# Moving the squares of the keys into the first slot of the projection loop, and the lane behind them one slot ahead

### What is the reference?

```python
h = layernorm(x) * (1 + ca) + sa
q = silu(conv4(h @ Wq)); k = silu(conv4(h @ Wk)); v = silu(conv4(h @ Wv))   # 6 heads, DK 64, DV 128
beta = sigmoid(h @ Wb); g = -exp(A_log) * softplus(h @ Wa + dt_bias)
q, k = q * rsqrt(sum(q*q)) * dk**-0.5, k * rsqrt(sum(k*k))                 # l2norm over a head
o = gated_delta_rule(q, k, v, g, beta)                                     # recurrent over 1024 steps
o = o * rsqrt(mean(o*o) + EPS) * norm_weight * silu(h @ Wg)
x = x + ga * (o @ Wo)
h = layernorm(x) * (1 + cb) + sb
x = x + gb * ((silu(h @ w_gate) * (h @ w_up)) @ w_down)
```

### Which lines change?

`k_stage` is the generator at the head of lane 0. Its first step now holds the Silu of the keys of batch 3 and both squares of the second half, and the second yields with nothing of its own, so the step that held the second square is gone. In slot 0 alone, lane 0 is advanced ahead of the consumption of the projection, so that ScalarE's program has the Silu and the two squares before `conv_in` of slot 0. The sum, the transposes, and every later generator of the lane come one slot earlier in the list, and with them lane 1, which waits for them.

```diff
     def k_stage():
         step("k_silu", b=3)
+        step("k2_square", g=2)
+        step("k2_square", g=3)
         yield
-        step("k2_square", g=2)
-        yield
-        step("k2_square", g=3)
         yield
         k2_sum(1)
         yield
...
             i, t = ahead.pop(0)
             proj_of[b] = t
+            if slot == 0:
+                side(0)
             if tile >= 9:
                 put_out()
                 o = os_["n"] % 3
```

### What did one profiled run look like?

How to read it: one execution, slowest core, us unless ns; L and a number is a source line. 1 busy time by engine, 2 the same in 40 slices (tenths; PEclk the granted TensorE clock), 3 DMA queues, 4 the chain that set the end, 5 groups by cost and what they waited for, 6 DMA issues and landing times.

```text
span 1109.3 us, 18622 instructions
## 1 busy us (share of the span) xinstructions
PE 1050.8 (95%) x7356; PEld 848.2 (76%) x7356; DVE 626.1 (56%) x986; ACT 378.2 (34%) x691; POOL 212.3 (19%) x166
## 2 busy tenths in 40 slices
PE   4899999998898999999789999999999999999998
PEld 2686667777777888888667787888888888888886
DVE  3778355999875777788745433334343423425356
ACT  3567465454446333334344111221221211222110
POOL 0332200011014554454320000000000000004091
PEclk9999999999899999999989998999999999999999
DMA  6503236738529456775612000000010100001223
GB/s 197 177 31 114 72 66 169 210 95 201 96 66 225 88 130 139 173 175 130 214 39 77 1 1 29 29 29 28 1 58 1 58 1 29 29 1 67 77 77 114
DMA packets 153399, 97.35 MB, mean 88 GB/s; under 512 B 93536, under 2 KB 130656, under 8 KB 153184
## 3 DMA queue, kind: packets, MB, share of 16 engines
q1 hardware_dynamic: 153312, 96.16, 32.1%
HBM read 64.67 MB, written 31.46 MB: 87 GB/s over the span
## 4 chain that ended last, share of the span: by engine, by line
PE 77%; DVE 11%; issue 4%; ACT 3%; DMA 2%; SPq 2%; POOL 0%; DVEq 0%; ACTq 0%
PE ps L1204 73%; DVE t L1793 5%; PE ps L1212 3%; DVE t L1885 3%; ACT t L1521 3%; DVE t L1798 1%; PE ps L1404 1%; DMA t<-in_x 1%; SPq L1084 1%; DMA t<-scrA 1%; SPq L1141 1%; DVE t L1873 1%; DVE t L1803 0%; DMA t<-scrU 0%; DVE t L1985 0%
## 5 line engine op out<-in xcount | busy, mean ns | idle before, releaser
L1204 PE MATMUL ps<-t,t 128*128 128x512 f32 (+6 forms) x6488 | 996.3, 338 | 40.6 <-DMA t<-in_wmod 8.5
L1204 PEld LDWEIGHTS ps<-t,t 128*128 128x128 f32 (+4 forms) x6488 | 788.4, 166 | 223.9 <-issue 37.9
L1793 DVE TENSOR_TENSOR t<-ps,t 128x512 f32<-128x512 f32 (+4 forms) x306 | 208.2, 700 | 262.5 <-PE ps L1204 246.2
L1521 ACT ACTIVATE t<-t 128x512 fp32r<-128x512 f32 (+7 forms) x342 | 190.9, 578 | 330.1 <-DVE t L1793 204.3
L1793 DVE TENSOR_TENSOR t<-t,t 128x512 fp32r<-128x512 f32 (+16 forms) x209 | 163.5, 787 | 122.1 <-ACT t L1521 112.0
L1521 ACT ACTIVATE t<-ps 128x512 f32<-128x512 f32 (+5 forms) x202 | 108.9, 551 | 315.6 <-PE ps L1204 307.2
L2263 POOL TENSOR_TENSOR t<-t,t 128x512 f32<-128x512 f32 x16 | 22.3, 1391 | 384.5 <-DVE t L1793 382.3
L1885 DVE SCALAR_TENSOR_TENSOR t<-ps,t,t 128x511 f32<-128x511 f32 (+2 forms) x108 | 80.3, 747 | 8.9 <-ACT t L1521 6.1
L1212 PE MATMUL ps<-t,t 128*128 128x128 f32 (+1 forms) x388 | 58.7, 287 | 12.4 <-DVE t L1798 7.9
L1212 PEld LDWEIGHTS ps<-t,t 128*128 128x128 f32 (+1 forms) x388 | 45.1, 146 | 25.9 <-DVE t L1798 13.8
L1521 ACT ACTIVATE t<-ps,t 128x512 f32<-128x512 f32 (+2 forms) x96 | 56.8, 621 | 20.6 <-PE ps L1212 10.6
(11 more groups left out here) (49 smaller groups left out, 233.1 us busy)
## 6 DMA issues: line engine op xcount, KB each, us to landing
scrU<-t SPq DMA_DIRECT2D x60, 256.0 KB, 2.9
t<-in_wf SPq DMA_DIRECT2D x16, 768.0 KB, 4.2
t<-scrU SPq DMA_DIRECT2D x32, 288.0 KB, 4.9
t<-in_wmod SPq DMA_DIRECT2D x6, 1024.0 KB, 6.3
t<-scrU SPq DMA_DIRECT2D x32, 192.0 KB, 3.6
t<-in_W SPq DMA_DIRECT2D x19, 256.0 KB, 2.8
t<-in_x SPq DMA_DIRECT2D x16, 256.0 KB, 4.0
t<-in_x SPq DMA_DIRECT2D x32, 128.0 KB, 2.9
```

The lines of the kernel that those rows point to most:

```text
L1204: return e.matmul(o, l, r_, start=start, stop=stop, skip_group_check=True)
L1521: return e.activation(o, i, f, **kw)
L1793: return e.tensor_tensor(o, a, b, op)
```

### How long did it take before?

| what | value |
|---|---|
| median of 3 runs | 1113.64 us (1111.12 to 1114.5) |
| profiled execution, own time | 1111.12 us |
| its span | 1109.3 us |
| TensorE matmul busy | 1050.8 us (95%) |
| VectorE busy | 626.1 us (56%) |
| ScalarE busy | 378.2 us (34%) |
| GpSimd busy | 212.3 us (19%) |
| mean granted TensorE clock | 0.986 of full speed |

### Faster or slower?

Slower: a run takes 0.59% more time than it did.

| what | before | after |
|---|---|---|
| median | 1112.88 us (1111.12 to 1114.5, 4 runs) | 1118.95 us (1118.57 to 1121.43, 4 runs) |
| ratio to before | | 1.0059, 95% interval 1.0043 to 1.0076 |
| profiled span | 1109.3 us | 1117.8 us |

What follows compares the result with a forecast made beforehand. The prediction took TensorE to bound the kernel where the change acts. It summed +0.3 us for the bank, +0.3 for the merges and -0.5 for better places of waits to near 0: 1113.6 us, range 1108.5 to 1118.5.

Steps and rivals of the forecast that it cites:

- the lane shift: Everything behind the squares in the lane (inverse, merges) one slot earlier; an earlier end of the merges frees nothing.
- how late the conv pass would be: First conv pass, slot 0: three ScalarE operations of 1.48 us ahead of it make it begin about 4.4 us later.
- the PSUM bank: Conv pass's bank free at about 102.5 instead of 98.0 us, wanted by TensorE at about 103; cost 0 to 0.5 us.
- a low clock: Behind the first merge's wait, 0.85 then 0.83; strongest other way: wait and low clock go, 1108.5 us; faster 0.27.
- the wait of the first merge: TensorE wait of 3.54 us in 270 to 280: moves with its cause, most of it stays, give or take 1 us.
- the merges: They meet one conv slot more and one gate slot fewer with VectorE busy; +0.3 us.
- better places of waits: Slightly better places of the waits after the one-slot move; -0.5 us.

### Why was the prediction wrong?

**What was expected.** No measurable change, 1113.6 us, in a range from 1108.5 to 1118.5, with a chance of 0.23 for slower; measured were 1118.95 us, slower by 0.59% (0.43% to 0.76%).

**The main cause of the outcome.** The Silu and the two squares in front of the conv pass of slot 0 occupy ScalarE for 4.4 us (95.39 to 99.77). VectorE's queue is the three conv taps and, behind them, the copy of a row of the modulation. The taps wait for the conv pass, so the copy comes at 102.61 instead of 97.94, 4.2 us late once the 0.47 us that stood ahead of the change are taken off, although its own input is long there (in the kernel that puts the copy ahead of the taps it runs at 96.64), and TensorE needs the copy for the group of matmuls behind the current projection: it stood idle for 4.28 us and then ran 4.56 us at a granted clock of 0.50. Together that is about 6.6 us by the rows, 6.2 us by the position of a later slot, and 6.07 us between the medians. Three runs show it. With the Silu and the squares early but the lane left in its old slots the kernel took 1119.8 us (ratio 1.0062), with the same wait of 4.3 us. With the changed kernel's order on ScalarE and TensorE, but that one copy put ahead of the taps, it took 1114.4 us (ratio 1.0016). And with the lane shift alone, and nothing ahead of the conv pass, it took 1111.49 us (0.9995) and TensorE did not stand still there for more than 0.1 us.

**Right: how late the conv pass would be.** Foreseen were 4.4 us, from three ScalarE operations of 1.48; the pass began at 99.68 instead of 94.99, of which 0.47 us was already there ahead of the change, so 4.2 us. The PSUM bank that the pass and its taps read was foreseen free at 102.5; the taps ended at 102.69.

**Wrong: what hangs on the delay.** This is the step that failed. The forecast followed one consequence of the late conv pass only, the PSUM bank, found that TensorE would want it back at about 103 us, and put the term at 0 to 0.5 us. The bank was indeed no wait of TensorE. But VectorE took its instructions in program order, and behind the late taps stood a copy that TensorE needed at 99.16 us and got at 103.29. The trace before had it: the copy of 0.68 us at 97.94, directly behind the taps, done at 98.62, and the matmul that reads it at 98.77. TensorE's projection ahead of that matmul ended at 98.69, so it was already idle for 0.08 us, and the matmul came 0.15 us behind the end of the copy in both kernels. The slack of this stage was nothing, though the bank had some 5 us (free at 98.0, wanted at about 103). In place of 0 to 0.5 us the term measured 6.2 us.

**Left out: what the clock loses behind a new wait.** The forecast did mention a low clock, but only behind the wait of the first merge. The wait added here took 2.3 us more from TensorE's clock than its own 4.28 us.

**Right: that the lane shift is worth about nothing.** The forecast's sum had +0.3 us for the merges and -0.5 us for better places of waits; with the shift alone the ratio was 0.9995 (0.998 to 1.0009). The long wait of the first merge moved along with its cause, 3.54 us before and 3.84 us after, as forecast.

**What stays open.** The two profiled spans differ by 8.5 us and the medians by 6.07. The profiled run of the kernel before was the fastest of its four, and over all runs on record (13 of the changed kernel, 21 of the one before, beside the experiments) the medians are 1119.41 and 1112.52 us, 6.9 us apart. In the two traces the changed kernel is 6.64 us behind at slot 8, 7.36 at the first merge (283.16 against 275.80) and 8.16 at the last (334.97 against 326.81), so some 1.5 us build up after the stall and its low clock are over. Between the same two places, slot 8 and the last merge, the kernel with the squares early and the lane unshifted fell back by 4.0 us, the one with the lane shift alone by 0.5, and the one with the copy ahead of the taps, which has the lane shift too, by 0.3, so the lane shift does not explain it. These are single profiles, and nothing here assigns that part.

### What carries over to other kernels?

When work is put ahead of an instruction on one engine, follow the engine behind it instruction by instruction, not only the buffer at hand: the first consumer of anything that stands behind the late instruction can set the slack, and here it was nothing while the PSUM bank had some 5 us. A gap of 0.1 us on the busiest engine can be the sign that it already waits for the instruction that you are about to delay. If the early work is worth having, move what others wait for ahead of what will be late; one VectorE copy put in front of three taps took back about three quarters of the loss (1.0059 to 1.0016). Price a new TensorE wait by its length plus what the clock loses behind it.

### What did the runs show of the hardware that was not expected?

A wait of 1.40 us on TensorE was followed by about 3.4 us at a granted clock of 0.50 (1.2 GHz), while one of 1.24 us, some 4 us later in the program and in another kernel, was followed by a clock of 1.00 throughout. In four kernels the waits of 4.28, 4.29, 1.40 and 1.24 us were followed by about 4.7, 7, 3.4 and 0 us at the low level, so the price of a wait varied between once and about twice its length. The moment of the fall varied also: inside the wait in one run (0.75 as the mean of it), and shortly behind its end in two others. What decides it these runs do not show.
